# Router ahead of the last power rounds, roots on GpSimd, and more unread products in the first stage

## The edit

TensorE makes the first tile's router logits before the ninth Gram product and turns the routing weights before the tenth sum; VectorE finds the top values before the products of round nine and the weights before those of round ten. One split (lo_part 1, 2) goes from VectorE to GpSimd, at the end of its first stage. The roots of the 11 x 6 sums go from ScalarE (a square root, with its table load) to GpSimd (a power of 0.5), at the head of the second stage. ScalarE loads the sigmoid's table ahead of three splits. More unread products stand at five places: 3 more behind round 1, 2 more behind rounds 9 and 10, 1 more behind each sum from round 2 on, 5 ahead of round 0, 7 ahead of round 2 and 4 ahead of the second tile's turns; 18 at the end of the stage go.

```diff
--- before.py
+++ after.py
@@ -941,6 +941,8 @@
                 nc.gpsimd.tensor_tensor(D["hl"][:, b, :], D["h"][:, b, :], D["hh"][:, b, :].bitcast(FP32),
                                         ALU.subtract).then_inc(m_hl, 1)
 
+            if m.beside:
+                power_roots(e)
             mlp_order(m, "gpsimd", prep, ((0, front),), nothing, (), nothing)
 
         def keep_busy(bank, units):
@@ -1098,7 +1100,7 @@
             for k in range(3):
                 last = nc.tensor.matmul(RAW[n % 2][:, k:k + 1], D["gram" if n else "w"][:, k, :], D["x"][:, k:k + 1], start=True, stop=True)
             last.then_inc(p_raw, 1)
-            keep_busy(IDLE_IN[n], 7 if n == 1 else 5)
+            keep_busy(IDLE_IN[n], 10 if n == 1 else 5 if n < 9 else 7)
 
         def power_products(e, n):
             D = rnn
@@ -1112,7 +1114,7 @@
             e.wait_ge(p_sq, 2 * n + 2)
             nc.tensor.matmul(SUMS[:, n, :], rnn["ones"][:, :], rnn["sq"][:, :], start=True, stop=True).then_inc(p_sum, 1)
             if n > 1:
-                keep_busy(IDLE_IN[n], 4)
+                keep_busy(IDLE_IN[n], 5)
 
         def power_next(e, n):
             D = rnn
@@ -1127,11 +1129,13 @@
 
         def power_sums(e):
             e.wait_ge(p_sum, ROUNDS)
-            nc.vector.tensor_scalar(rnn["sums"][:, :, :], SUMS, 0.0, None, ALU.max).then_inc(p_gain, 1)
+            nc.vector.tensor_scalar(rnn["sums"][:, :, :], SUMS, 1e-36, None, ALU.max)
+            nc.vector.memset(rnn["spare"][:, 0:1], 0.5).then_inc(p_gain, 1)
 
         def power_roots(e):
             e.wait_ge(p_gain, 1)
-            nc.scalar.activation(rnn["norm"][:, :, :], rnn["sums"][:, :, :], ACT.Sqrt).then_inc(p_norm, 1)
+            nc.gpsimd.tensor_tensor(rnn["norm"][:, :, :], rnn["sums"][:, :, :], rnn["spare"][:, 0:1, None].to_broadcast([P, ROUNDS, 6]),
+                                    ALU.pow).then_inc(p_norm, 1)
 
         def power_gains(e):
             D = rnn
@@ -1298,16 +1302,16 @@
             power_products(e, 8)
             rows_vector(e)
             power_next(e, 8)
+            lo_part(e, V.tensor_tensor, 1, 0)
             e.wait_ge(g_pconst, 2)
             ml_pads(e)
+            opening(4)
             power_products(e, 9)
-            lo_part(e, V.tensor_tensor, 1, 0)
+            lo_part(e, V.tensor_tensor, 1, 1)
             power_next(e, 9)
-            lo_part(e, V.tensor_tensor, 1, 1)
+            opening(5)
             power_products(e, 10)
-            opening(4, 5)
             power_sums(e)
-            lo_part(e, V.tensor_tensor, 1, 2)
 
         def lin_pool(e, ln0, opening):
             D = lin
@@ -1334,6 +1338,7 @@
                     opening(0)
             unrolled(LIN_DEPTH, todo)
             opening(2)
+            lo_part(e, nc.gpsimd.tensor_tensor, 1, 2)
 
         def lin_scalar(e, ln0, opening):
             D = lin
@@ -1387,12 +1392,11 @@
                 if 4 <= tau <= 6:
                     hi_scalar(e, 0, tau - 4)
             unrolled(LIN_DEPTH, todo)
+            S.preload_act_table(ACT.Sigmoid)
             for k in range(3):
                 hi_scalar(e, 1, k)
                 if k < 2:
                     opening(2 + k)
-            S.preload_act_table(ACT.Sqrt)
-            power_roots(e)
             S.preload_act_table(ACT.Silu)
             opening(7)
 
@@ -1441,6 +1445,8 @@
                     power_raw(e, 5)
                 i = tile(5)
                 if i is not None:
+                    if i:
+                        keep_busy(IDLE_IN[3], 4)
                     e.wait_ge(l_unit, i + 1)
                     e.wait_ge(l_qT, i)
                     for k in range(SUP):
@@ -1455,6 +1461,7 @@
                                         start=(i % 2 == 0 and k == 0), stop=(i % 2 == 1 and k == SUP - 1))
                     last.then_inc(l_kv, 1)
                     if i == 0:
+                        keep_busy(IDLE_IN[2], 7)
                         power_raw(e, 2)
                         power_sum(e, 2)
                         power_raw(e, 3)
@@ -1477,6 +1484,7 @@
                         last = T.matmul(banks[1 + k][:, 0:3 * C], D["ones"][:, :], D["bias"][:, 0:3 * C], start=False, stop=True)
                     last.then_inc(l_qkv, 1)
                 if tau == 4:
+                    keep_busy(IDLE_IN[0], 5)
                     e.wait_ge(l_evd, NSUP)
                     power_raw(e, 0)
                     power_sum(e, 0)
@@ -1491,15 +1499,13 @@
                     keep_busy(banks[2], 4)
             unrolled(LIN_DEPTH, todo)
             power_sum(e, 8)
+            opening(3)
             power_raw(e, 9)
-            opening(3)
             keep_busy(banks[2], 4)
             power_sum(e, 9)
             power_raw(e, 10)
+            opening(7)
             power_sum(e, 10)
-            keep_busy(banks[2], 14)
-            opening(7)
-            keep_busy(banks[2], 4)
 
 
         RNN_DEPTH = 3
```

## What the kernel has to compute

```python
x = x + L0_attn_a(layernorm(x))      # q, k of unit length; out = q (k^T v); projection
x = x + L0_ffn(layernorm(x))         # 32 experts, sigmoid router, top 8
x = x + L0_attn_b(layernorm(x))      # linear recurrence, W_A, W_B, W_C divided by sigma

def _spectral_normalize(W):          # 10 rounds, then sigma
    def body(u, _):
        v = W.T @ u
        v = v / (jnp.linalg.norm(v) + 1e-12)
        u = W @ v
        u = u / (jnp.linalg.norm(u) + 1e-12)
        return (u, None)

logits = jnp.dot(x, Wr) + br         # router of L0_ffn
aff = jax.nn.sigmoid(logits)
top_v, top_i = jax.lax.top_k(aff, 8)
top_w = top_v / (jnp.sum(top_v, axis=-1, keepdims=True) + 1e-09)
```

## Where the time went without the edit

| what | value |
|---|---|
| time, median of 3 (lowest, highest) | 590.52 us (588.46, 593.04) |
| the profiled execution: its time, its span | 594.81 us, 593.0 us |
| span of cores 0 to 7, us | 593.0, 591.9, 581.3, 589.0, 587.6, 581.7, 585.5, 582.1 |
| mean granted clock of cores 0 to 7 | 0.927, 0.929, 0.947, 0.926, 0.926, 0.941, 0.927, 0.943 |
| granted clock of cores 0 to 7 from 30 to 40 us | 0.50, 1.00, 1.00, 0.53, 0.50, 1.00, 0.51, 1.00 |
| core 0, busy over the span: PE, DVE, ACT, POOL | 85%, 68%, 50%, 48% |

### Its profile

The page is one execution under the profiler, slowest core; times in us unless marked ns, Lnnn a source line. Parts: engine busy times, 40 slices in busy tenths (PEclk is TensorE's granted clock), DMA queues, the critical chain, the costliest instruction groups (busy, mean ns, idle before and its releaser), DMA issues. The chain is left out here.

```text
span 593.0 us, 7605 instructions; the slowest of 8 cores (581.3 to 593.0 us)
## 1 busy us (share of the span) xinstructions
PE 501.6 (85%) x2392; PEld 342.7 (58%) x2392; DVE 404.0 (68%) x975; ACT 297.7 (50%) x509; POOL 283.7 (48%) x259
## 2 busy tenths in 40 slices
PE   7899899997877999999559855869497988897895
PEld 4698577885646777865224212344275856656673
DVE  5437767874345658743598899999958856766383
ACT  2622567665503576657655863448336545323252
POOL 3231156565361456654289768889305652100133
PEclk9859999999889899999859996898798999999898
DMA  7660242440010423420143232320012410000040
GB/s 161 140 175 19 67 149 79 124 143 18 2 36 3 146 91 115 131 94 1 30 116 108 88 93 55 90 85 37 2 48 60 116 27 1 1 1 1 1 105 22
DMA packets 36316, 41.25 MB, mean 70 GB/s; under 512 B 14303, under 2 KB 21724, under 8 KB 36276
## 3 DMA queue, kind: packets, MB, share of 16 engines
q1 hardware_dynamic: 36276, 40.77, 25.0%
HBM read 40.05 MB, written 0.70 MB: 69 GB/s over the span
## 5 line engine op out<-in xcount | busy, mean ns | idle before, releaser
L941 POOL TENSOR_TENSOR mlp_hl<-mlp_h,mlp_hh 128x512 fp32r<-128x512 f32 x95 | 122.3, 1290 | 112.3 <-ACT mlp_hh L884 112.2
L884 ACT ACTIVATE mlp_hh<-mlp_h 128x512 fp32r<-128x512 f32 x95 | 59.8, 630 | 61.4 <-PE bank L969 35.7
L1908 POOL TENSOR_TENSOR ssm_dbu<-ssm_du,ssm_bs 128x512 f32<-128x512 f32 x64 | 80.6, 1288 | 14.2 <-DVE ssm_st L1846 6.9
L948 PE MATMUL bank<-minus_half,identb 128*128 128x256 bf16 x574 | 83.8, 289 | 3.0 <-POOLq L409 2.3
L967 PE MATMUL bank<-mlp_xh,f_hi 128*128 128x512 f32 x182 | 76.2, 419 | 5.4 <-ACTq L2687 2.7
L2119 PE MATMUL bank<-ssm_sc,ident 128*128 128x512 f32 x128 | 66.9, 654 | 13.8 <-POOL ssm_sc L1918 12.0
L805 DVE SCALAR_TENSOR_TENSOR bank<-bank,bu_sb,mlp_sil 128x512 f32<-128x512 f32 x64 | 48.4, 756 | 39.1 <-ACT mlp_sil L896 38.9
L969 PE MATMUL bank<-mlp_xh,f_lo 128*128 128x512 f32 x182 | 72.7, 399 | 0.0
L968 PE MATMUL bank<-mlp_xl,f_hi 128*128 128x512 f32 x182 | 72.5, 398 | 0.0
L948 PEld LDWEIGHTS bank<-minus_half,identb 128*128 128x128 bf16 x574 | 58.5, 108 | 18.4 <-issue 6.1
L817 DVE TENSOR_TENSOR mlp_h<-bank,mlp_wb 128x512 f32<-128x512 f32 x88 | 60.9, 692 | 11.1 <-issue 5.0
(11 more groups left out here) (458 smaller groups left out, 882.9 us busy)
## 6 DMA issues: line engine op xcount, KB each, us to landing
mlp_wb<-mlp_rows SPq DMA_DIRECT2D x128, 128.0 KB, 3.0
ssm_bs<-ssm_rows SPq DMA_DIRECT2D x16, 512.0 KB, 3.7
mlp_wb<-mlp_rows SPq DMA_DIRECT2D x20, 256.0 KB, 4.2
ssm_cs<-ssm_rows SPq DMA_DIRECT2D x7, 256.0 KB, 4.4
st<-in_L_ffn_w SPq DMA_DIRECT2D x3, 512.0 KB, 5.4
st<-in_L_ffn_Wg SPq DMA_DIRECT2D x2, 512.0 KB, 7.3
st<-in_L_ffn_Wu SPq DMA_DIRECT2D x2, 512.0 KB, 9.3
st<-in_L_ffn_Wd SPq DMA_DIRECT2D x2, 512.0 KB, 8.4
```

Source lines behind the costliest of these rows:

```text
L884: nc.scalar.activation(D["hh"][:, b, :], D["h"][:, b, :], ACT.Copy).then_inc(m_hh, 1)
L941: nc.gpsimd.tensor_tensor(D["hl"][:, b, :], D["h"][:, b, :], D["hh"][:, b, :].bitcast(FP32), ALU.subtract).then_inc(m_hl, 1)
L948: nc.tensor.matmul(bank[:, 0:2 * P], identb[:, :], minus_half[:, :].bitcast(BF16), start=True, stop=True)
L1908: G.tensor_tensor(D["dbu"][:, u % DBU_RING, :], D["du"][c % 2][:, blk, :], D["bs"][:, g % 2, n % GROUP, :], ALU.mult).then_inc(s_dbu, 1)
```

## A guess before measuring

Clock and tail set stage one's length on core 0: 4.9 + 1.5 - 1 = 5.4 us gained on cores 0, 3, 4, 6, only 0.5 on others. The slowest core counts, so 3.5 of 590.5: 587.0 us, range 581.5 to 592.5.

## Measured

New time over old: 1.011, so slower.

The changed kernel takes 597.53 us (median of 4 runs, 596.50 to 603.16) against 591.78 us before (4 runs, 588.46 to 593.22): a ratio of 1.011, 95% interval 1.0063 to 1.0157. It is slower by 1.1%, outside the predicted range (581.5 to 592.5 us). The profiled execution took 603.16 us, its slowest core, core 3, 601.4 us; the spans of cores 0 to 7 are 594.8, 590.7, 599.7, 601.4, 592.4, 600.4, 596.1 and 595.4 us.

A forecast was written before the change was run, and what follows sets the result against it.

The forecast's parts named there:

- the way to end slower: Head of stage two: GpSimd's power, if by columns, takes some 13 us for 66; some 6 us lost, 594 us.
- the new order saves 1.5 us on every core: End of stage one: VectorE loses 1.5 us, top values and split move ahead of round ten; 1.5 us gained everywhere.
- The freed tail: End of stage one: root and both splits' wait go, so the routing weights' copy ends near 64, not 65.69 us.
- the unread products cost 1 us: Stage one: about 18 more ahead of work waiting for TensorE, 0.11 us each, up to 2 us, half in idle time.
- give 4.9 us back: Stage one's Gram products: if the unread products hold the clock, 35.9 us on core 0 against 31.0 on core 2.
- the slowest core counts: Whole kernel: core 1, at 591.9 us, kept its clock in stage one, so only 3.5 us of gain is taken.

## Review

### Why the prediction was wrong

The main cause is the power on GpSimd. At the head of the second stage it raises 66 columns to 0.5 in 10.91 us; the second tile's normalisation and the first rounded remainder stand behind it. TensorE waits 5.9 us for the remainder and comes back at half its clock (0.50 from 75 to 80 us on the slowest core), and the stage, up to its second residual addition, takes 89.2 us (median over the cores) for some 82 before. With a product in the power's place (0.30 us) it takes 80.65 us and the kernel 1.0002 times the time before (0.9962 to 1.0042); the power put into the old kernel by itself gives 1.0102. The change as a whole gives 1.011.

The forecast was a gain of 3.5 us, with nothing for the power. Measured, everything but the power came to no gain (1.0002), and the power to a loss of some 6.4 us (1.011 over 1.0002, of 591.8 us).

- The power was named as the way to end slower: 13 us if it goes by columns, 6 us lost, 594 us. The mechanism was right. The step that failed is that these 6 us were put at nothing in the sum, without a reason, and ending slower by over 1% was given 0.09; the range ended at 592.5, below this way's own 594. The only size at hand, 1.02 us for 4 columns beside 0.20 us for a product, could not tell a price by column from a price by instruction. Measured: 10.91 us, and 8.5 us in the stage (89.2 less 80.65). Of these, 6.1 are the later start of the remainder: GpSimd's additional work less 4.5 us by which it may be late. The other 2.4 fit the lower clock behind TensorE's wait: with the power for 36 of the columns and a product for the rest the remainder starts 1.5 us later, the clock stays at 1.00 there, and the stage is only 1.75 us longer. The 6 us came near, but the prediction worked them out from no row, so part of that is luck.
- That the new order saves 1.5 us on every core was wrong in sign. With a product in the power's place and the unread products between the rounds as before, the rest of the first stage, counted from its first power product, took 40.1 to 40.2 us, against 38.0 on a core with the full clock before. The prediction counted VectorE's work that goes from the end (1.5 us of split) and ScalarE's root (which starts at 63.53 us on core 0, not at 63.80 as it read) and table load, and did not ask what the splits and the top values do at their new place: the power rounds are a chain, and the squares of round nine now wait behind them, so its sum comes 3.2 us later in the changed kernel. The freed tail is real (0.8 us with the roots alone moved), and smaller than that. Which of the moved pieces costs how much was not run apart.
- That the unread products cost 1 us and, if they hold the clock, give 4.9 us back on cores that had lost it was right in kind. Alone they cost 0.5 us, left such cores 4.5 us or more ahead (38.5 us for 43.0 to 44.8), held 1.00 on all eight, and made the kernel 0.9947 times as long (0.9907 to 0.9986). With the new order beside them and a product in the power's place this gain is not seen (1.0002, with intervals that overlap; the stage at 41.1 us for 38.5).
- That the slowest core counts, so that not all of a stage's gain arrives, is not settled by these runs. Of the power's 8.5 us, the same on all cores, about 6.4 arrived, but the intervals of the two ratios leave room for all of it. With the product in place the two stretches sum to 121.75 us, 3 us less than on a core that lost its clock before (43.0 and 81.8), and the time was the same. In that kernel the spans go from 582.5 to 590.3 us after stages that differ by little, so the later stages decide there; the shortest of these cores has a mean granted clock of 0.943, the longest one of 0.932. Which waits of theirs do it was not tried.

The Trainium skill's page "Trainium Architecture — The Big Picture", section "The five engines, in one table", gives transcendentals to ScalarE and its tables. The trace agrees: ScalarE's square root of the same 66 columns took 0.26 us before, and the table load beside it 1.28 us, against 10.91 us for GpSimd's power.

### What to carry to other kernels

Before an operation goes to an idle engine, price it at its own size from two sizes of the same function there: idle time there is only worth its slack, the time by which its next result may come later before another engine waits for it, here 4.5 us. When work is moved ahead of a step of a serial chain, look for who waits behind it, not only for the place it leaves. A change of three parts is worth three runs: here the unread products alone gave 0.5%, the power alone took 1.0%, the new order made its stage 2.6 us longer beside the unread products (41.1 us for 38.5), and the whole shows only the sum.

### What was not expected of the hardware

GpSimd's power goes by columns: 1.01 us for 4, 6.12 for 36, 10.91 for 66, an estimate of 0.16 us each beside 0.37 us, from the first and the last of these, which gives 6.1 us for 36. A product of 66 takes 0.30 us.

With the additional unread products the granted clock between 25 and 45 us was 1.00 in all 32 core records of four kernels; without them it was lower in 9 of 24 (three kernels), down to 0.57.

A VectorE instruction on 128 x 4 that takes 0.17 us took 1.11 us (54.94 to 56.05 us on core 3) while GpSimd did the split that was moved to it, and ended with it (53.68 to 56.02). The Trainium skill's page "SBUF — State Buffer", section "Who interferes with whom", says that GpSimd and VectorE share a port pair, that an instruction of this kind, a tensor_scalar, can need it, and that the one of the two that has it holds it for its whole instruction. The trace agrees with that here: the end of the one is the end of the other, to 0.03 us.
